# Dense graph walks: float32r parts in one product of 512 columns, counts widened by the scalar engine

## What was changed

The projected rows are kept as two float32r parts instead of three bf16 parts, side by side, so that one product of 512 columns covers both. The counts arrive in seven pieces of 896 columns, each with a buffer of its own, and the scalar engine copies each piece from fp16 to a float32r buffer, of which there are two. Both halves of the bank are then added, one copied out by the scalar engine first. The projections write two parts instead of three. The parts lie where the arena begins; the bias row and the block of zeros move to other places.

```diff
@@ -97,6 +98,10 @@
 assert NVB * VB == NBP * EB and NVB <= P
 assert KEYS <= 512 and BP % OR == 0 and UW >= PG and UNITS % UR == 0
 assert NG * TB == NT
+CT = 7
+NC = NT // CT
+CW = CT * P
+assert NC * CT == NT and NC % 2 == 1
 
 
 def wait(eng, sem, value):
@@ -201,12 +207,12 @@
         assert send_at + 2 * 2 * TB * RW <= ARENA
 
         zeros_at = NT * AW + 4 * PCOL + UN * EB + 2 * UN * AW + 2 * RB * AW + P
-        parts = arena[:, 0:NT * 3 * D // 2].bitcast(BF16).rearrange("p (t k d) -> p t k d", t=NT, k=3)
-        parts_flat = parts.rearrange("p t k d -> p (t k d)")
-        ring_at = NT * 3 * D // 2
-        a_ring = arena[:, ring_at:ring_at + AT].bitcast(F16).rearrange("p (u a n) -> p u a n", u=2, a=NT)
+        parts = nc.alloc_sbuf_tensor_at("parts", [P, NT * 2 * D], F32R, offset=arena_at).ap()
+        ring_at = NT * 2 * D
+        a_ring = arena[:, ring_at:ring_at + AT // 2].bitcast(F16).rearrange("p (c n) -> p c n", c=NC)
         wgcn_at = ARENA - KC * D
-        assert ring_at + AT <= used[0]
+        lists_end = used[0]
+        used[0] = max(used[0], ring_at + AT // 2)
         wgcn = arena[:, wgcn_at:wgcn_at + KC * D].rearrange("p (c n) -> p c n", c=KC)
         x_back = arena[:, 0:NT * D].rearrange("p (t d) -> p t d", t=NT)
 
@@ -235,6 +241,9 @@
         lb_sb = sb("lb_sb", [P, KC, NE])
         bn_g = room(D)
         bn_b = room(D)
+        bias_row = room(D)
+        assert used[0] <= wgcn_at
+        a_wide = sb("a_wide", [P, 2 * CW], F32R)
         centre, total, squares = (rings[:, n * D:(n + 1) * D] for n in range(3))
         own_row = rings[:, 3 * D:5 * D].rearrange("p (u d) -> p u d", u=2)
         square = rings[:, 5 * D:7 * D].rearrange("p (u d) -> p u d", u=2)
@@ -1248,12 +1257,14 @@
             a_in, o_pe, o_v, o_r, o_c, o_acc, o_blank, o_wiped, o_k, o_d, o_s, o_sq, o_first, o_mean, o_clear = (
                 sem(tag + "_" + n) for n in ("bias", "pe", "v", "r", "c", "acc", "blank", "wiped",
                                              "k", "d", "s", "sq", "first", "mean", "clear"))
-            blank = arena[:, ring_at + AT:ring_at + AT + ZCOL]
-            assert ring_at + AT + ZCOL <= bias_at
             wipe_to = expert_flat.rearrange("(p i j c) -> p i j c", p=P, i=VT // 2, j=4)
-            s_a = [sem(f"{tag}_a{u}") for u in range(2)]
+            s_a = [sem(f"{tag}_a{c}") for c in range(NC)]
+            o_cv, o_used, o_h = (sem(tag + "_" + n) for n in ("cv", "used", "h"))
             seen = yt_ring[:, 0:2, :]
             pick = stage_flat[:, 0:4 * P].rearrange("p (u k n) -> p u k n", u=2, k=2)
+            upper = yt_ring[:, 2, :]
+            blank = stage_flat[:, 4 * P:4 * P + ZCOL]
+            assert 4 * P + ZCOL <= TB * AW
             half = VT // 2
 
             def steps(eng, body):
@@ -1266,16 +1277,17 @@
             with nc.Block() as block:
                 @block.sync
                 def _(sp):
-                    sp.dma_start(bias_bc, bias.partition_broadcast(P)).then_inc(a_in, 16)
+                    sp.dma_start(bias_row, bias.partition_broadcast(P)).then_inc(a_in, 16)
                     sp.dma_start(bn_g, g.partition_broadcast(P)).then_inc(a_in, 16)
                     sp.dma_start(bn_b, bt.partition_broadcast(P)).then_inc(a_in, 16)
 
                     def body(i):
                         for u in range(2):
                             t = 2 * i + u
-                            wait(sp, o_pe, t - 1)
-                            sp.dma_start(a_ring[:, u, :, :].rearrange("p a n -> p (a n)"),
-                                         counts[bass.ds(t * P, P), :]).then_inc(s_a[u], 16)
+                            for c in range(NC):
+                                wait(sp, o_cv, NC * (t - 1) + c + 1)
+                                sp.dma_start(a_ring[:, c, :],
+                                             counts[bass.ds(t * P, P), c * CW:(c + 1) * CW]).then_inc(s_a[c], 16)
                         if wipe:
                             wait(sp, o_blank, 1)
                             sp.dma_start(wipe_to[:, bass.ds(i, 1), :, :].rearrange("p i j c -> p (i j) c"),
@@ -1296,18 +1308,22 @@
 
                     def tile(i, u):
                         t = 2 * i + u
-                        pe.wait_ge(s_a[u], 16 * i + 16)
                         wait(pe, o_v, t - 1)
-                        for a in range(NT):
-                            for k in range(3):
-                                last = pe.matmul(psum[u][:, 0:D], a_ring[:, u, a, :], parts[:, a, k, :],
-                                                 start=(a == 0 and k == 0), stop=(a == NT - 1 and k == 2))
-                            if a == 7 and not (isinstance(i, int) and i == 0):
-                                rows_of(t - 2, u)
-                            if a == 23 and isinstance(t, int) and t == 2:
-                                pe.wait_ge(o_first, 1)
-                                pe.matmul(psum[4][:, 0:D], ones[:, :], xres[:, 0, :], start=True, stop=True).then_inc(o_mean, 1)
-                        last.then_inc(o_pe, 1)
+                        for c in range(NC):
+                            pe.wait_ge(o_cv, NC * t + c + 1)
+                            for n in range(CT):
+                                a = CT * c + n
+                                at = (u + c) % 2 * CW + n * P
+                                last = pe.matmul(psum[u][:, 0:2 * D], a_wide[:, at:at + P],
+                                                 parts[:, a * 2 * D:(a + 1) * 2 * D],
+                                                 start=(a == 0), stop=(a == NT - 1))
+                                if c == 2 and n == 1 and not (isinstance(i, int) and i == 0):
+                                    rows_of(t - 2, u)
+                                if c == 4 and n == 1 and isinstance(t, int) and t == 2:
+                                    pe.wait_ge(o_first, 1)
+                                    pe.matmul(psum[4][:, 0:D], ones[:, :], xres[:, 0, :],
+                                              start=True, stop=True).then_inc(o_mean, 1)
+                            last.then_inc(o_used, 1)
 
                     def body(i):
                         for u in range(2):
@@ -1317,19 +1333,35 @@
 
                 @block.scalar
                 def _(act):
+                    def widen(t, u, c):
+                        act.wait_ge(s_a[c], 16 * t + 16)
+                        wait(act, o_used, NC * t + c - 1)
+                        w = (u + c) % 2
+                        act.copy(a_wide[:, w * CW:(w + 1) * CW], a_ring[:, c, :]).then_inc(o_cv, 1)
+
+                    def upper_sum(t, u):
+                        act.wait_ge(o_used, NC * t + NC)
+                        wait(act, o_v, t)
+                        act.copy(upper, psum[u][:, 0:D]).then_inc(o_h, 1)
+
+                    def squares_of(r, u):
+                        act.wait_ge(o_d, r + 1)
+                        wait(act, o_s, r - 1)
+                        act.activation(square[:, u, :], xflat[:, bass.ds(r * D, D)], ACT.Square).then_inc(o_sq, 1)
+
                     def body(i):
                         for u in range(2):
                             t = 2 * i + u
-                            act.wait_ge(o_pe, t + 1)
-                            wait(act, o_r, t - 1)
-                            act.copy(seen[:, u, :], psum[u][:, 0:D]).then_inc(o_v, 1)
-                            if not (isinstance(t, int) and t == 0):
-                                act.wait_ge(o_d, t)
-
-                                wait(act, o_s, t - 2)
-                                act.activation(square[:, 1 - u, :], xflat[:, bass.ds((t - 1) * D, D)],
-                                               ACT.Square).then_inc(o_sq, 1)
+                            early = isinstance(t, int)
+                            for c in range(NC):
+                                widen(t, u, c)
+                                if c == 1 and not (early and t < 1):
+                                    upper_sum(t - 1, 1 - u)
+                                if c == 5 and not (early and t < 2):
+                                    squares_of(t - 2, u)
                     steps(act, body)
+                    upper_sum(VT - 1, 1)
+                    squares_of(NT - 1, 0)
 
                 @block.vector
                 def _(dve):
@@ -1341,6 +1373,11 @@
                         dve.tensor_scalar(pick[:, u, 1, :], iota_n[:, :], flat[:, bass.ds(r + VT + 1, 1)], None,
                                           ALU.is_equal).then_inc(o_c, 1)
 
+                    def whole(t, u):
+                        dve.wait_ge(o_h, t + 1)
+                        wait(dve, o_r, t - 1)
+                        dve.tensor_tensor(seen[:, u, :], upper, psum[u][:, D:2 * D], ALU.add).then_inc(o_v, 1)
+
                     def squared(r, u, n):
                         dve.wait_ge(o_sq, r + 1)
                         wait(dve, o_s, r)
@@ -1349,16 +1386,15 @@
```

(54 more changed lines are left out.)

## The computation

```python
def _gcn_conv(z, W, b, row, col, n):        # n = 6250 nodes, 256 features, 200000 edges and self loops
    norm = dis[row] * dis[col]              # dis = 1 / sqrt(degree)
    h = z @ W
    msg = h[row] * norm[:, None]
    return jax.ops.segment_sum(msg, col, num_segments=n) + b

z = _gcn_conv(x, W0, b0, row, col, n)
z = _batchnorm(jax.nn.relu(z), g0, bt0)
z = _gcn_conv(z, W1, b1, row, col, n)
z = _batchnorm(jax.nn.relu(z), g1, bt1)
```

## The kernel as it stood

| what | value |
|---|---|
| median time | 6369.06 us |
| span of the profiled execution | 6360.0 us |
| PE busy | 5078.5 us (80%) |
| DVE busy | 3418.3 us (54%) |
| ACT busy | 2221.6 us (35%) |
| L1303, products of the walks | first starts at 3515.4, last at 5312.0 us |
| L1303, busy | 1625.5 us in 14700 instructions |

### Its profile

How to read it: one execution, slowest core, us unless ns; L and a number is a source line. 1 busy time by engine, 2 the same in 40 slices (tenths; PEclk the granted TensorE clock), 3 DMA queues, 4 the chain that set the end, 5 groups by cost and what they waited for, 6 DMA issues and landing times. The chain is left out here.

```text
span 6360.0 us, 126605 instructions
## 1 busy us (share of the span) xinstructions
PE 5078.5 (80%) x34156; PEld 4102.2 (64%) x34157; DVE 3418.3 (54%) x10342; ACT 2221.6 (35%) x6042; POOL 2366.8 (37%) x2057
## 2 busy tenths in 40 slices
PE   2666655578888888865996999998999995399997
PEld 1443322255555555545995888887888885399997
DVE  6798766688888888885555111215111114422222
ACT  0335666655555555553334000003000003433332
POOL 2577777167777777743220000000000001522221
PEclk9899877699999999976998999999999997599998
DMA  4478888345555555544662444441222224466665
GB/s 135 125 232 268 277 288 288 140 143 151 148 150 152 151 150 150 150 121 157 181 182 78 154 159 157 156 153 58 104 91 101 91 93 135 140 180 181 182 181 167
DMA packets 448185, 1001.49 MB, mean 157 GB/s; under 512 B 56342, under 2 KB 313741, under 8 KB 428396
## 3 DMA queue, kind: packets, MB, share of 16 engines
q1 hardware_dynamic: 328700, 650.61, 31.7%
q0 software_dynamic: 112144, 268.88, 15.6%
q10 hardware_dynamic: 7200, 80.28, 3.1%
HBM read 713.62 MB, written 295.09 MB: 159 GB/s over the span
## 5 line engine op out<-in xcount | busy, mean ns | idle before, releaser
L690 POOL DMA_INDIRECT arena<-table,arena x1664 | 1886.2, 1134 | 668.1 <-issue 497.3
L1303 PE MATMUL banks<-arena 128*128 128x256 bf16 x14700 | 1625.5, 273 | 24.8 <-DMA arena<-counts 24.8
L1303 PEld LDWEIGHTS banks<-arena 128*128 128x128 f16 x14700 | 1440.4, 98 | 205.9 <-DMA arena<-counts 25.5
L869 PE MATMUL banks<-arena 128*128 128x261 f32 x3328 | 994.4, 423 | 229.0 <-DVE arena L807 69.7
L2026 POOL DMA_INDIRECT expert_in<-arena,slot x147 | 160.9, 1094 | 2153.3 <-DVEq L1971 2111.5
L620 PE MATMUL banks<-arena 128*128 128x392 bf16 x2368 | 603.2, 407 | 408.1 <-ACT banks L648 215.0
L869 PEld LDWEIGHTS banks<-arena 128*128 128x128 f32 x3328 | 587.4, 196 | 364.9 <-issue 135.1
L620 PEld LDWEIGHTS banks<-arena 128*128 128x128 bf16 x2368 | 337.6, 149 | 673.4 <-issue 630.8
L1357 DVE TENSOR_TENSOR rings<-rings,banks 128x256 f32<-128x256 f32 x98 | 41.3, 421 | 1345.9 <-PE banks L1295 1345.9
L2209 ACT ACTIVATE rings<-banks,b_sb 128x128 f32<-128x128 f32 x1296 | 369.3, 368 | 828.3 <-PE banks L2242 828.3
L2242 PEld LDWEIGHTS banks<-yt_ring,arena 128*128 128x128 f32 x5184 | 607.8, 193 | 15.2 <-DVE yt_ring L2131 4.0
(11 more groups left out here) (344 smaller groups left out, 5279.9 us busy)
## 6 DMA issues: line engine op xcount, KB each, us to landing
arena<-counts SPq DMA_DIRECT2D x100, 1568.0 KB, 6.5
arena<-in_L_ffn_W SPq DMA_DIRECT2D x114, 1024.0 KB, 10.0
edge_rows<-arena SPq DMA_DIRECT2D x312, 264.0 KB, 3.3
arena<-edge_rows SPq DMA_DIRECT2D x312, 264.0 KB
counts<-arena ACTq DMA_DIRECT2D x50, 1568.0 KB, 6.4
arena<-in_L_ffn_w SPq DMA_DIRECT2D x64, 1024.0 KB, 8.4
expert_in<-arena SPq DMA_DIRECT2D x25, 2028.0 KB
arena<-table,arena POOLq DMA_INDIRECT x1664, 3.9
```

What stands on the lines that cost most here:

```text
L690: pool.indirect_dma_start(out=got[:, u, j, :], out_offset=None, in_=table0, in_offset=bass.IndirectOffsetOnAxis(ap=src_sb[:, 2 * pair + j: ...
L869: last = pe.matmul(banks_a[u][:, 0:mw], onehot[:, u, j, :], msg[:, u % RB, j, 0:mw], start=(j == 0), stop=(j == 1))
L1303: last = pe.matmul(psum[u][:, 0:D], a_ring[:, u, a, :], parts[:, a, k, :], start=(a == 0 and k == 0), stop=(a == NT - 1 and k == 2))
```

## Forecast, written ahead of the run

The prediction took TensorE to bound both walks: 6369 us, less 520 for 100 tiles, less 20 for the projections, plus 5 for filling the first pieces, gives 5834. It predicted 5835 us, range 5775 to 5980.

## Timing with the edit

Run time went down by 7.5%.

The changed kernel takes 5890.33 us, the median of 4 runs (5886.74 to 5894.51), against 6369.69 us before, also the median of 4 (6365.82 to 6374.42). The ratio is 0.9247, with a 95% interval of 0.9234 to 0.926: 479 us faster.

A forecast was written before the change was run, and what follows sets the result against it.

The forecast's parts named there:

- TensorE bounds both walks, a tile is 16.9 us: Both walks before the change: TensorE runs products back to back, 147 a tile, 16.9 us a tile, 1690 us for 100 tiles.
- the scalar engine only copies once a tile: In the walks before the change, the scalar engine copies once a tile and otherwise waits for TensorE.
- A float32r product of 512 columns costs 0.220 us: In the walks, float32r streams as fast as bf16: 0.224 us at most, 0.220 taken, 10.8 us a tile for 49 products.
- the other terms of a tile: Four float32 row-picking instructions stay at 0.226 us each, 0.9 us; a tile takes 11.7 us and saves 5.2.
- The casts and the other new work stay beside TensorE: In the walks, seven casts of about 0.93 us, the upper sum and the square make 7.3 us a tile, under 11.7.
- Weight loads go under the products: In the walks, weight loads stay hidden under the products, as before the change; no time added.
- The projections give 20 us, the start costs 5: Projections lose a vector subtraction of 0.416 us a tile and a scalar cast, 20 us; filling first pieces adds 5.
- The strongest way to slower: Float32r streams only as fast as one float32 instruction: 0.452 us a product, 23.0 us a tile, about 6960 us; slower 0.12.
- the reasons given for its upper side: Weight loads not hidden, late pieces or a lower clock would put the time mostly above the sum, up to 5980 us.

## Looking back

### Why the time came out as it did, and where the prediction missed

The main cause is that TensorE streams 512 columns per block of counts instead of 768, in walks where, from the first product to the last tile, nothing else holds it up. A tile, the work on one block of 128 rows of counts, went from 16.92 to 12.33 us, which over 100 tiles is 459 us; measured from first product to last, the walks gave 456 of the 479 us. Two runs separate the columns from what changed with them. With the same 768 columns in two products instead of three the kernel took 6357.98 us, a ratio of 0.998, so fewer instructions and weight loads are worth almost nothing. With 512 columns of plain bf16 and no widening at all it took 5822.31 us. Float32r, with which two parts stand in for three, makes the walks about 90 us longer than in that run (12.33 against 11.43 us a tile); 22 us saved around the walks, which the bf16 run lacked, leave a difference of 68 us.

**TensorE bounds both walks, a tile is 16.9 us.** Right: 16.92 us. The remark beside it that the scalar engine only copies once a tile was incomplete, as it also squares once a tile, 0.416 us; nothing hangs on that.

**A float32r product of 512 columns costs 0.220 us.** This is the step that failed, in size. It costs (12.33 - 0.86) / 49 = 0.234 us. Over 4900 products that is 69 us less gain than forecast; rounding in the other terms of a tile gave 8 us back, and the tiles saved 459 us rather than 520. The 0.220 rested on the assumption that float32r streams as fast as bf16, and the bf16 rows give even less, because they were misread: the length of a merged row runs to the end of the last product, and the ends of pipelined products overlap. In the row of 53 products in 5.95 us, 52 spacings and one length of 0.273 us make 0.109 us each, not 0.112; 16 float32 instructions in 3.62 us, each 0.379 us long, are spaced 0.216 us, not 0.226. So at bf16 speed the product would have taken 0.216 to 0.218 us, and with bf16 parts it did take 0.216. Read rightly, the forecast would have been some 10 to 20 us further off, so the misreading helped it by luck. By the Trainium skill (TensorE: Matmul & The Clock Gate, "Wait — 56ns, not 53.3ns?") a warm product is spaced N / 2.4 GHz + about 2.5 ns, 215.7 ns at 512 columns. This case agrees for bf16, at 0.109 and 0.216 us; the float32r product's 0.234 lies above it, and the measurement decides.

What takes the extra 0.018 us is shown only in part. It is not the scalar engine's writes (with the cast cut to 8 columns the tile took 12.32 us) nor the transfers (with those cut as well, 12.32 us), nor the clock (granted 1.00 of full speed in all the stretches compared). At full clock it grows with the columns: split in two products of 256, the float32r product was 0.010 us above bf16 each time, and the tile grew only from 12.33 to 12.53 us although its weight loads doubled.

The first products of a walk, at a granted clock of 0.50, narrow it further. There seven products of 512 columns take the same 3.19 us in float32r (the changed kernel, first line) as in bf16 (the run with two bf16 parts, second line), from the first start to the last end; start to start they are 0.427 us apart in both:

```profile
3508.03 3.19 PE L1317 MATMUL banks<-parts,a_wide 128*128 128x512 f32 x7
3529.22 3.19 PE L1302 MATMUL banks<-arena 128*128 128x512 bf16 x7
```

So the extra is not a fixed number of TensorE's cycles for each column, which would show at 1.2 GHz too, and twice as long. Something else sets the pace at 2.4 GHz. What that is, and whether it lies with the wider moving rows or with the wider weights under them, no run separates.

**The casts and the other new work stay beside TensorE.** Right. The cast of 896 columns took 0.942 us where 0.93 was forecast, the scalar engine was busy 291 us in 500, which is 7.2 us a tile where 7.3 was forecast, and TensorE waited for a cast twice, once at the start of each walk:

```profile
DVE yt_ring L1379 <- ACT yt_ring L1345: 644.4, 99, 16.3
ACT a_wide L1340 <- PE banks L1317: 514.6, 692, 2.7
...
PE banks L1317 <- ACT a_wide L1340: 18.6, 2, 9.8
ACT a_wide L1340 <- DMA arena<-counts: 15.6, 2, 8.3
```

These are the waits of the changed kernel over both walks: who waited for whom, then us in total, times, and the longest. The scalar engine waited 692 times for TensorE and twice for counts.

**Weight loads go under the products.** Right in effect: a float32r weight load is 188 ns long where the fp16 one was 98, and yet, with twice as many of them over the same columns, a tile grew by only 0.2 us. The Trainium skill (the same page, "Weight-path perf modes — Fast Weight Load (FWL) and DoubleRow") has the fast weight load only for types other than FP32; the trace agrees as far as the lengths go.

**The projections give 20 us, the start costs 5.** The forecast was 15 us net, and 22 were measured. The projections gave 16 of them, a little less than forecast; that TensorE limits what comes back was right, since in the second projection the vector engine lost 20.4 us of subtractions, TensorE's waits for it fell from 7.6 to 0.4 us, and the stage gained about 9. The start had the wrong sign: TensorE's wait before the first product of a walk fell by 3 us, as the smaller first piece of counts lands sooner by more than its widening takes. The vector engine's subtraction and the scalar engine's cast were not taken out one by one.

**The strongest way to slower,** float32r at the pace of one float32 instruction, 0.452 us a product and 6960 us, did not happen. The whole forecast, 5835 us, was 55 us too fast: 69 us from the float32r product, less 8 us of rounding and 7 us in projections and start. The measured time lies inside the stated range of 5775 to 5980, but none of the reasons given for its upper side, exposed weight loads, late pieces or a lower clock, is what moved it there.

### What to carry to other kernels

Where TensorE is busy back to back, count the columns it streams: going from three passes of 256 columns to two gave the time in that ratio, but for 8% on the new product for its type, while merging products over the same columns gave 0.2%. An engine idle for most of a stage can pay for the wider type, here 6.6 us of casts a tile under 12.3 us of products. Here the casts had two buffers and ran a piece ahead; what fewer buffers would cost was not tried. When a spacing is read from a merged row, take the last product's own length off first, or count instructions over a long stretch.

### What the runs showed of the hardware

A float32r product against float32r weights is spaced 0.234 us at 512 columns and 0.119 us at 256, where bf16 against fp16 is spaced 0.216 and 0.109 us, all at a granted clock of 1.00. That is 8 to 9% more, and it is not contention with the scalar engine or with DMA. At a granted clock of 0.50 the two types are spaced alike, 0.427 us at 512 columns and 0.213 at 256.

The same bytes cost the DMA engines more when cut into seven transfers with shorter rows. In the second walk, 96 GB/s in rows of 12,544 bytes took a share of 0.27; 130 GB/s in rows of 1,792 bytes took 0.47, which is 29% more engine time per byte. The length of the rows and the size of a transfer changed together and were not separated. With the whole rows at 141 GB/s in the two-part bf16 kernel the share was 0.39, as before per byte:

```profile
4250.00:4750.00 500.00, 500.00 (x2319) 242.85 (x2318) 142.68 (x396) 34.73 (x88) 0.00 (x0) 1.00 0.39 141
```

It cost nothing here, since a piece lands in 2.5 us and is issued about a tile ahead. In the first walk, which also writes zeros to HBM, the share had reached 0.70; by an estimate from that figure alone, a walk some 30% shorter would have the DMA engines busy all the time.
